# Two graph layers on one core: adjacency products from transposed tiles with row sums from a ones column, in place of scaled and transposed matrices

**Profile.** One profiled execution on the slowest core, in us unless ns is written; L12 is line 12 of the kernel. 1 busy time (PEld: TensorE's weight loads), 2 busy tenths in 40 slices (PEclk: granted clock), 3 DMA queues, 4 the chain that ended last, 5 costly groups with the idle time before them and its releaser, 6 DMA issues.

```text
span 468.4 us, 9196 instructions
## 1 busy us (share of the span) xinstructions
PE 436.8 (93%) x2800; PEld 384.3 (82%) x2800; DVE 375.1 (80%) x960; ACT 207.0 (44%) x520; POOL 265.2 (57%) x480
## 2 busy tenths in 40 slices
PE   6898999999999999999999999999999999999975
PEld 5687888888888888888888888888888888888964
DVE  4578888888888888888888888888888888888864
ACT  3454454334545334445433454533444543345421
POOL 1243556765556665555676555667555567655552
PEclk9999999999999999999999999999999999999998
DMA  7520332223332222333222333222233322232001
GB/s 202 144 71 12 90 86 80 63 47 88 90 90 78 77 51 62 90 90 89 72 63 48 86 90 90 82 74 54 58 90 90 89 74 61 50 85 90 24 23 47
DMA packets 91437, 35.56 MB, mean 76 GB/s; under 512 B 65184, under 2 KB 90912, under 8 KB 91424
## 3 DMA queue, kind: packets, MB, share of 16 engines
q1 hardware_dynamic: 90864, 34.75, 28.4%
q10 hardware_dynamic: 560, 0.66, 0.5%
HBM read 27.00 MB, written 8.39 MB: 76 GB/s over the span
## 4 chain that ended last, share of the span: by engine, by line
PE 59%; DVE 19%; POOL 10%; issue 6%; ACT 3%; DMA 1%; POOLq 1%; ACTq 0%; DVEq 0%
PE vh_ps L782 20%; PE go_ps L782 18%; DVE trans L580 12%; PE u_ps L782 10%; POOL trans L297 9%; PE tb_ps L791 7%; DVE y L627 4%; PE ta_ps L791 3%; ACT g_hi L360 3%; PE u_ps L820 1%; DMA aw<-in_L_gnn_aw 1%; DVE row_inv L590 1%; DVE row_inv L588 1%; DVE score_scratch L506 1%; POOL res L282 0%
## 5 line engine op out<-in xcount | busy, mean ns | idle before, releaser
L290 POOL TENSOR_TENSOR xt_lo<-xt,xt_hi 128x512 fp32r<-128x512 f32 x30 | 40.2, 1340 | 90.6 <-ACT xt_hi L360 90.6
L297 POOL TENSOR_TENSOR trans<-trans,row_inv 128x512 f32<-128x512 f32 x32 | 44.9, 1402 | 54.2 <-DVE row_inv L590 54.2
L360 ACT ACTIVATE tt_hi<-tb_ps 128x512 fp32r<-128x512 f32 x32 | 19.1, 598 | 122.8 <-PE tb_ps L791 122.8
L782 PE MATMUL vh_ps<-w_lo,xt_hi 128*128 128x512 f32 x128 | 46.7, 446 | 13.7 <-DVE y L627 13.2
L580 DVE SCALAR_TENSOR_TENSOR trans<-adj,steep 128x256 f32<-128x256 f32 x64 | 55.9, 911 | 0.0
L272 POOL TENSOR_TENSOR ln_rstd<-ln_var,minus_half 128x2 f32<-128x2 f32 x64 | 44.4, 694 | 9.1
L360 ACT ACTIVATE u_hi<-u_ps 128x512 fp32r<-128x512 f32 x32 | 19.2, 600 | 68.2 <-PE u_ps L782 68.2
L596 DVE BATCH_NORM_STATS2 bn<-y 128x6 f32<-128x256 f32 x124 | 46.7, 418 | 2.1
L782 PE MATMUL go_ps<-wax_lo,x1t_hi 128*128 128x512 f32 (+1 forms) x128 | 41.9, 408 | 1.1 <-DVE x1t_lo L496 1.1
L496 DVE TENSOR_TENSOR tt_lo<-tb_ps,tt_hi 128x512 fp32r<-128x512 f32 x32 | 22.1, 692 | 24.5 <-ACT tt_hi L360 24.5
L782 PE MATMUL vh_ps<-w_hi,xt_lo 128*128 128x512 f32 x128 | 40.6, 399 | 0.0
(11 more groups left out here) (125 smaller groups left out, 1251.7 us busy)
## 6 DMA issues: line engine op xcount, KB each, us to landing
x<-in_x SPq DMA_DIRECT2D x32, 256.0 KB, 2.9
adj<-in_adj SPq DMA_DIRECT2D x32, 256.0 KB, 2.7
result<-res SPq DMA_DIRECT2D x31, 256.0 KB, 2.2
xs<-in_x SPq DMA_DIRECT2D x120, 64.0 KB, 2.4
wk<-in_L_gnn_Wk SPq DMA_DIRECT2D x3, 256.0 KB, 7.6
wcat<-in_L_gnn_W SPq DMA_DIRECT2D x1, 512.0 KB, 4.0
bk<-in_L_gnn_bk SPq DMA_DIRECT2D x1, 384.0 KB, 4.7
wv<-in_L_gnn_Wv ACTq DMA_DIRECT2D x1, 256.0 KB, 3.8
```

What stands on the lines that cost most here:

```text
L290: nc.gpsimd.tensor_tensor(xt_lo[:, c % 2], xt[:], xt_hi[:, c % 2].bitcast(f32), ALU.subtract).then_inc(xt_split, 1)
L297: nc.gpsimd.tensor_tensor(trans[:], trans[:], row_inv[:, :, None].broadcast_to([P, NB, N]), ALU.mult).then_inc(g_t, 1)
L360: nc.scalar.activation(dst, src, ACT.Copy).then_inc(finished, 1)
L782: last = nc.tensor.matmul(dst, lh[:, kb, rows], rh[:, kb], start=first, stop=True, skip_group_check=True)
```

**Timings so far.**

| | before |
|---|---|
| time, median of 3 runs | 468.71 us (468.01 to 469.76) |
| span of the profiled execution | 468.4 us; no time of its own is recorded beside the three (468.01, 468.71, 469.76) |
| instructions | 9196 |
| PE busy | 436.8 us (93%), 2800 matmuls and transposes |
| DVE busy | 375.1 us (80%) |
| POOL busy | 265.2 us (57%) |
| ACT busy | 207.0 us (44%) |
| granted TensorE clock | 0.9 to 1.0 of full speed in nearly every slice |
| chain that ended last | PE 59%, DVE 19%, POOL 10%, issue 6%, ACT 3% |
| first x by W product of the second graph | starts at 29.0 us |
| DVE statistics of 256 columns | 418 ns each, 124 of them |
| DVE low part of g, 256 columns | 421 ns each |
| ACT high part of g, 256 columns | 397 ns each |
| POOL power in the normalisation, 2 columns | 694 ns each |
| ACT table load, once, at 1.8 us | 1.28 us |
| DMA packets | 91437, of them 65184 under 512 B; 76 GB/s on average |

**Task.**

```python
def _L0_gnn_ref(X, A, Wv, bv, aw, ab, Wk, bk):
    Xw = X @ Wv + bv
    sj = Xw @ aw[:d, 0]
    si = Xw @ aw[d:, 0]
    e = jax.nn.leaky_relu(sj[:, None, :] + si[:, :, None] + ab[0], negative_slope=0.2)
    alpha_matrix = A * jnp.exp(e)
    transition = alpha_matrix / (jnp.sum(alpha_matrix, axis=-1, keepdims=True) + 1e-12)
    H, Xk = 0, X
    for k in range(Wk.shape[0]):          # K = 3
        H = H + Xk @ Wk[k] + bk[k]
        Xk = jnp.einsum('bij,bjd->bid', transition, Xk)
    return jax.nn.relu(H)

def _L1_gnn_ref(x, adj, W):
    deg = jnp.sum(adj, axis=-1, keepdims=True)
    agg = jnp.einsum('bij,bjf->bif', adj, x) / jnp.maximum(deg, 1e-6)
    return jax.nn.relu(jnp.einsum('bnf,of->bno', jnp.concatenate([x, agg], axis=2), W))

x = _layernorm(x + _L0_gnn_ref(x, adj, ...), axis=-1)
x = _layernorm(x + _L1_gnn_ref(x, adj, W), axis=-1)
```

**Modification.** The adjacency matrix now also arrives in 32-wide tiles and is transposed by VectorE's block transpose, before anything is computed from it. The edge weights E are computed directly in transposed form: ScalarE applies a leaky ReLU (Prelu) to the transposed scores, then one exponential into PSUM, and VectorE multiplies once. E and A are not normalised: two columns of ones behind U and G give the row sums as extra columns of the product, and VectorE divides the products (E U, E V, A G) by them and adds the X W terms, which ScalarE or VectorE has copied out of PSUM. TensorE no longer transposes T and B. The splits of E and A are made by ScalarE (high) and GpSimd (low). The first normalisation's scaling moves from GpSimd to ScalarE. The second layer runs one iteration later than before, the first graphs also use the tiled loads, the last graph has no stream of its own, and the loop is written out for all graphs.

```diff
-    UNROLL = 4
-    LOOPED = (GRAPHS - 2 - FIRST_LOOPED) // UNROLL * UNROLL
+    SJ, SI, COLS = 0, 1, 2
+    ONES = 2
...
+    adj_tiles = adj_in.rearrange("g (q a) (d c b) -> g c a d q b", a=TILE, b=TILE, c=P // TILE)
...
+        si_ps = u_ps[:, :, 384:512]
+        w_ps = u_ps[:, :, 0:N]
...
+            def iteration(k):
+                store(k - 3)
+                load_x(k + 1)
+                load_x_tiles(k + 4)
+                load_adj_tiles(k + 3)
...
-            def scale_t(base, c):
-                if here(base, c):
-                    gp.wait_ge(v_inv, done(base, c))
-                    nc.gpsimd.tensor_tensor(trans[:], trans[:], row_inv[:, :, None].broadcast_to([P, NB, N]),
-                                            ALU.mult).then_inc(g_t, 1)
-            def make_b(base, c):
-                if here(base, c):
-                    gp.wait_ge(v_deg, done(base, c))
-                    if here(base, c - 1):
-                        gp.wait_ge(p_bt, done(base, c - 1))
-                    nc.gpsimd.tensor_tensor(badj[:], adj[:, c % 2],
-                                            deg_inv[:, :, None].broadcast_to([P, NB, N]), ALU.mult).then_inc(g_badj, 1)
...
+            def low_at(c):
+                if here(c):
+                    gp.wait_ge(a_at, done(c))
+                    low(at_lo[:, c % 2], at[:, c % 4], at_hi[:, c % 2], g_at)
+            def low_e(c):
+                if here(c):
+                    gp.wait_ge(a_e, done(c))
+                    low(et_lo[:, c % 2], et[:, c % 2], et_hi[:, c % 2], g_e)
+            def low_v(c):
+                if here(c):
+                    gp.wait_ge(a_v, done(c))
+                    low(v_lo[:], v[:], v_hi[:], g_v)
...
+            def iteration(k):
+                normalise_second(k - 3)
+                low_e(k)
+                deviation_first(k - 1)
+                low_xt(k + 2)
+                low_at(k - 1)
+                low_v(k)
...
+            def exponentials(c):
+                if here(c):
+                    act.wait_ge(p_si, done(c))
+                    for jb in range(NB):
+                        nc.scalar.activation(z[:, jb].rearrange("p (b q) -> p b q", q=P), si_ps, ACT.Prelu,
+                                             bias=scores[:, jb, SJ:SJ + 1], alpha=SLOPE).then_inc(a_z, 1)
+                    act.wait_ge(a_z, done_block(c, NB - 1))
+                    nc.scalar.activation(w_ps, z[:], ACT.Exp).then_inc(a_exp, 1)
+            def copy_xw1(c):
+                if here(c):
+                    act.wait_ge(p_vh, done(c))
+                    nc.scalar.activation(xw1[:], vh_ps[:, :, 0:D], ACT.Copy).then_inc(a_xw1, 1)
+            def high_e(c):
+                if here(c):
+                    act.wait_ge(v_e, done(c))
+                    if here(c - 2):
+                        act.wait_ge(p_ev, done(c - 2))
+                    high(et_hi[:, c % 2], et[:, c % 2], a_e)
+            def high_xt(c):
+                if here(c):
+                    act.wait_ge(v_xt, done(c))
+                    if here(c - 2):
+                        act.wait_ge(p_vh, done(c - 2))
+                    high(xt_hi[:, c % 2], xt[:, c % 2], a_xt)
+            def high_at(c):
+                if here(c):
+                    act.wait_ge(v_at, done(c))
+                    if here(c - 2):
+                        act.wait_ge(p_ag, done(c - 2))
+                    high(at_hi[:, c % 2], at[:, c % 4], a_at)
+            def high_g(c):
+                if here(c):
+                    for b in range(NB):
+                        act.wait_ge(p_g, done_block(c, b))
+                        nc.scalar.activation(xwx[:, b], go_ps[:, b, D:2 * D], ACT.Copy)
+                        high(g_hi[:, b, 0:D], go_ps[:, b, 0:D], a_g)
+            def normalise_first(c):
+                if here(c):
+                    act.wait_ge(g_ln1, done(c))
+                    for b in range(NB):
+                        last = nc.scalar.activation(x1[:, c % 4, b], y1[:, b], ACT.Identity,
+                                                    bias=ln_shift[:, 0, b:b + 1], scale=ln_rstd[:, 0, b:b + 1])
+                    last.then_inc(a_x1, 1)
+            def high_u(c):
+                if here(c):
+                    act.wait_ge(v_scores, done(c))
+                    high(u_hi[:, c % 2, :, 0:D], u_ps[:, :, 0:D], a_u)
+            def high_v(c):
+                if here(c):
+                    act.wait_ge(v_v, done(c))
+                    high(v_hi[:], v[:], a_v)
+            def iteration(k):
+                high_x1(k - 2)
+                exponentials(k)
+                copy_xw1(k)
+                high_e(k)
+                high_at(k - 1)
+                high_xt(k + 2)
+                high_g(k - 2)
+                normalise_first(k - 1)
+                high_u(k + 1)
+                high_v(k)
...
+            def second_sum(c):
+                if here(c):
+                    dve.wait_ge(p_ag, done(c))
+                    nc.vector.tensor_scalar(deg_inv[:], go_ps[:, :, D], DEG_EPS, None, ALU.max).then_inc(v_degc, 1)
+                    dve.wait_ge(v_degc, done(c))
+                    nc.vector.reciprocal(deg_inv[:], deg_inv[:]).then_inc(v_deg, 1)
+                    dve.wait_ge(v_deg, done(c))
+                    for b in range(NB):
+                        nc.vector.scalar_tensor_tensor(go_ps[:, b, 0:D], go_ps[:, b, 0:D], deg_inv[:, b:b + 1],
+                                                       xwx[:, b], ALU.mult, ALU.add).then_inc(v_o, 1)
+                    if here(c - 1):
+                        dve.wait_ge(g_res, done(c - 1))
+                    dve.wait_ge(v_o, done_block(c, NB - 1))
+                    nc.vector.scalar_tensor_tensor(y2[:], go_ps[:, :, 0:D], 0.0, x1[:, c % 4], ALU.max,
+                                                   ALU.add).then_inc(v_y2, 1)
+            def second_statistics(c):
+                if here(c):
+                    statistics(c, y2, v_y2, bn2, mv2, v_mv2)
+            def low_x1(c):
+                if here(c):
+                    dve.wait_ge(a_x1t, done(c))
+                    low(x1t_lo[:], ta_ps[:], x1t_hi[:], v_x1t)
+            def edge_weights(c):
+                if here(c):
+                    dve.wait_ge(a_exp, done(c))
+                    dve.wait_ge(v_at, done(c))
+                    if here(c - 2):
+                        dve.wait_ge(g_e, done(c - 2))
+                    nc.vector.tensor_tensor(et[:, c % 2], w_ps, at[:, c % 4], ALU.mult).then_inc(v_e, 1)
+            def add_bias(c):
+                if here(c):
+                    dve.wait_ge(a_xw1, done(c))
+                    nc.vector.tensor_tensor(xw0[:, c % 2], vh_ps[:, :, D:2 * D],
+                                            bias[:, None, :].broadcast_to([P, NB, D]), ALU.add).then_inc(v_xw0, 1)
+            def first_sum(c):
+                if here(c):
+                    dve.wait_ge(p_ev, done(c))
+                    for b in range(NB):
+                        nc.vector.scalar_tensor_tensor(e_ps[:, b], e_ps[:, b], row_inv[:, b:b + 1], xw0[:, c % 2, b],
+                                                       ALU.mult, ALU.add).then_inc(v_h, 1)
+                    if here(c - 1):
+                        dve.wait_ge(a_x1, done(c - 1))
+                    dve.wait_ge(s_x[c % 2], landed(c))
+                    dve.wait_ge(v_h, done_block(c, NB - 1))
+                    nc.vector.scalar_tensor_tensor(y1[:], e_ps[:], 0.0, x[:, c % 2], ALU.max, ALU.add).then_inc(v_y1, 1)
+                    statistics(c, y1, v_y1, bn1, mv1, v_mv1)
+            def transpose_x(c):
+                if here(c):
+                    if here(c - 2):
+                        dve.wait_ge(g_xt, done(c - 2))
+                    dve.wait_ge(s_xs[c % 2], landed(c, TRANSFERS))
+                    nc.vector.transpose(xt[:, c % 2].rearrange("p d n -> p (d n)"),
+                                        xs[:, c % 2].rearrange("p d q b -> p (d q b)")).then_inc(v_xt, 1)
+            def transpose_adj(c):
+                if here(c):
+                    if here(c - 4):
+                        dve.wait_ge(g_at, done(c - 4))
+                    dve.wait_ge(s_adj[c % 2], landed(c, TRANSFERS))
+                    nc.vector.transpose(at[:, c % 4].rearrange("p d n -> p (d n)"),
+                                        adjs[:, c % 2].rearrange("p d q b -> p (d q b)")).then_inc(v_at, 1)
+            def low_g(c):
+                if here(c):
+                    for b in range(NB):
+                        dve.wait_ge(a_g, done_block(c, b))
+                        low(g_lo[:, b, 0:D], go_ps[:, b, 0:D], g_hi[:, b, 0:D], v_g)
+            def score_sums(c):
+                if here(c):
+                    dve.wait_ge(p_u, done(c))
+                    nc.vector.tensor_tensor(scores[:], u_ps[:, :, D:D + COLS],
+                                            score_const[:, None, :].broadcast_to([P, NB, COLS]),
```

(146 more changed lines are left out.)

719 lines of the change are left out of this document (161 added, 558 removed).

**Effect.** The edit hardly moved the run time (+0.49%).

| | before | after |
|---|---|---|
| time, median of 20 runs each | 468.50 us (466.89 to 470.58) | 470.80 us (469.33 to 473.11) |
| ratio | | 1.0049 (1.0035 to 1.0063) |
| span of the profiled execution (its own time) | 468.4 us | 467.8 us (469.65) |
| PE, DVE, ACT, POOL busy | 437, 375, 207, 265 us | 420, 358, 242, 277 us |
| DMA packets, of them under 512 B | 91437, 65184 | 154553, 136464 |

The time did not fall: it is 2.3 us longer by the medians, half a per cent. The two profiled executions differ by 0.6 us the other way, so about 3 us of the comparison lie in the spread from run to run (4 us in either kernel) and no stage is named for them.

A forecast was written before the change was run, and what follows sets the result against it. The prediction took TensorE, with waits for VectorE, to set the pace before, and a chain across engines after. Its terms, 469 - 19 + 12 - 3, gave 459 us; it said 456 us, range 438 to 473.

The forecast's parts named there:

- The start: Before the steady periods: start stays near 29 us, plus or minus 2, with adjacency tiles queued ahead of weights.
- short first iteration: First iteration of the loop: its shortness returns 3 us of the time.
- The steady state: Middle graphs: a chain over TensorE, VectorE and ScalarE holds the period at 13.2 us with handovers, against 13.83 before.
- The saving: Steady periods: 0.63 us per graph, taken times 30, saves 19 us.
- The tail: After the last x by W product starts: unsplit and one stage deeper, ends 37 us later instead of 25, +12.
- A deduction without a row: Final sum: 459 us lowered to 456, since a chain overlapping somewhat better (12.9 us) would give 450.
- The named danger: ScalarE: function table reloaded between Prelu and Exp, twice per graph at 1.28 us; chain about 14.3, time 490 us.
- the chain in the forecast: One period: x by W product, VectorE's sum and transpose, ScalarE's calls, VectorE's division; 13.05 us, 13.2 with handovers.

**Why the prediction was wrong.**

The main cause of the measured outcome is that the kernel after can't use the TensorE time which the change frees: ScalarE's call order holds every graph at 13.24 us, and the 15.3 us that the middle gains against before (27 periods of 13.80) are given back by the tail (+12.9 us) and the start (+1.9 us). With three ScalarE calls reordered and no work changed, the same kernel takes 430.3 us instead of 470.8, at 12.00 us per graph, and its start is 6.3 us shorter as well.

Point by point, for a forecast of 456 us (438 to 473, 80% for faster) against 470.8 measured, which is inside the range and on the wrong side of 468.5. Graphs are counted from 0. Of the miss of 14.8 us about 4.9 lie in the start, 3.7 in the steady periods, 3 in a deduction without a row, 0.9 in the tail, and about 3 in the spread from run to run, less 0.5 for a kernel before that was taken at 469 us.

- **The start failed as a step, and is the largest part of the miss.** The forecast let the X by W product of graph 1 start near 29 us and took 3 us back for a short first iteration, which has less work than the later ones. Measured: graph 1 at 30.1 us, then 14.1 and 15.1 us to the next two; from graph 1 to graph 4 it is 42.3 us, against 41.5 before. The first iteration was short in work, but its chain over the other engines was not. TensorE stood idle for 4 us in it, waiting for the parts of u: the scores were there at 40.2 us, and ScalarE made the high part of u from 41.6 on, behind the normalisation. Then TensorE's clock was granted at half (1.2 of 2.4 GHz) from about 42 to 48 us, and the next X by W product took 4.9 us instead of 2.8. With the gaps filled by idle transposes those two periods were 12.6 and 13.1 us and the time 2.2 us shorter. With the high part of u ahead of the normalisation they were 12.7 and 13.9 us, with all three ScalarE calls reordered 11.1 and 12.8, and then graph 4 started at 66.1 us: 4.4 us earlier than before. So a shorter start was there to be had, behind ScalarE's order. How much of this is the order and how much the clock is not separated: with the three calls reordered the clock was also at full around 32 to 35 us, where it was at half after.
- **The steady state was read rightly as a mechanism, and its size came out by some luck.** The forecast said that a chain from the X by W product over VectorE's first sum and x transpose, ScalarE's high part of x, copies of g, normalisation and high part of u, and back to VectorE, would hold the period at 13.2 us and not let it fall to TensorE's 12.1. Measured: 13.24 us. Of its links the copies of g were put at 1.5 us and held the chain for 1.05, while the first sum with its statistics (2.5, measured 2.7) and the normalisation (0.75, measured 1.0) were too short, so that the errors cancel. With the high part of u ahead of the normalisation the period was 12.92 us (458.6 us in all), with the parts of g ahead of the high part of x 12.69 us (454.7 us), with both 12.00. With eight idle transposes per graph put back, the time stayed at 470.8 us. So TensorE had slack, and its removed transposes brought nothing by themselves as long as that chain holds.
- **GpSimd is not the limit, though the page's chain says so.** It names GpSimd for 41% of the span after, and for 44% in the kernel with reordered ScalarE calls, which is 40 us faster with the same GpSimd work. The chain there follows an in-order engine back through its own instructions.
- **The saving was multiplied too often.** 0.63 us times 30 graphs gave 19 us. The steady period rules 27 or 28 graphs; measured 0.57 times 27, 15.3 us.
- **The tail was sized rightly, but as a sum, not by its causes.** 12 us were forecast, 12.9 measured. Restoring an ordinary tail in the kernel before cost that kernel 8.5 us of tail (about 1.8 of them by a half clock that the kernel after doesn't have) and 9.5 us of time. The other 4.4 us are put down to the longer way of one graph, which no run isolates: in the last graph E U starts 7.8 us behind the X by W product, where T U started 3.4 us behind it.
- **A deduction without a row.** The terms summed to 459 us and the text took 3 off for an overlap that no row showed; the chain did not overlap better.
- **The named danger did not come.** ScalarE was feared to reload its function table between Prelu and Exp. The trace after has one table load, at 2.9 us, of 1283 ns, as before. By the Trainium skill, page "ScalarE activation tables: per-element evaluation and per-set limits", section "What a function is on this engine", "two functions in one set need no switch", and two in different sets are one load of 1283 ns apart. The one load of this trace took just that, and that there is no second one is what the page states for functions in one set.

What should have been asked is what the chain in the forecast was made of. It was written down call by call, with ScalarE at each of its middle links. The copies of g had their input long before, and the high part of u waited for nothing but those late copies and the normalisation ahead of it. A chain that holds only by the order of calls on one engine gives the size of what can be won by another order, here 1.24 us per graph, more than twice what the change itself won.

What is open: where in the kernel before the 0.57 us per graph came from. The 911 ns of its edge products are a mean of two sizes. In a steady graph the first of the pair took 0.41 us and the second 1.51 us, and in each of these 29 graphs the slow one began 0.1 us after GpSimd had begun the low part of x:

```profile
303.05 0.41 DVE L580 SCALAR_TENSOR_TENSOR trans<-adj,steep 128x256 f32<-128x256 f32 x1
...
303.28 1.34 POOL L290 TENSOR_TENSOR xt_lo<-xt,xt_hi 128x512 fp32r<-128x512 f32 x1 [2.97 <-ACT xt_hi L360]
...
303.39 1.51 DVE L580 SCALAR_TENSOR_TENSOR trans<-adj,steep 128x256 f32<-128x256 f32 x1
```

The change removed these products; no run here changed that alone, and that GpSimd's instruction is the reason is not shown either.

**What to carry to other kernels.**

When a change takes work from the busiest engine, follow one period to what releases that engine next, and look whether an in-order engine on that path does a ready call behind one that still waits; moving such calls costs nothing and was worth 40 us here. Count separately the steady periods, the first few and the last: a slower start and a deeper tail without its hand-made stream cost a fixed 15 us, which ate nearly the whole gain of 27 graphs. In filling and draining stretches, gaps of TensorE had a second price through its clock: filling those of the start brought 2.2 us.

**What the runs showed of the hardware that was not expected.**

TensorE's busy time does not tell whether it is the limit. With idle transposes it was shown 259.66 of 260 us busy (95.5% without them) at the same 13.22 us per graph, while the kernel with reordered ScalarE calls, also busy throughout, did one in 12.00 us. The Trainium skill, page "Perfetto Trace Analysis", section "Identifying the Most-Contended Engine", says that matmul busy time is no good measure of how close a kernel is to its roofline and offers the arithmetic done per time and the busy share of weight loads. Here that share was 83% in the kernel after, 90% with the idle transposes (233.02 of 260) and 91% with the reordered calls (236.65 of 260), so it rose on work of no use as well. What separated the kernels was the work done per time, read here as starts per graph.

VectorE's multiply-add of 256 columns with a per-row scalar took 480 to 488 ns when it read PSUM, where the one on SBUF of the kernel before took 0.41 to 0.42 us in the median; two of them in a row took 0.88 us.
